# Seven Strassen products in place of eight for K, U, gate and up, over pairs of token tiles

## The edit

The four token tiles form two pairs, and the projections to K, U, gate and up are taken for a pair and 256 columns at a time. Two halves of the 512 input features by two tiles by two column blocks make a 2x2x2 product of blocks, computed as seven block products (six matmuls each) in the Winograd form of Strassen's scheme: the inputs are weight blocks, token blocks and sums of them. GpSimd makes the four weight sums and all low parts of weights; the token sums are made once per pair and, for the pair that is used second, kept in DRAM. Products 1, 5 share a PSUM bank, as do 3, 6 and 4, 7; ScalarE copies product 1 out, and VectorE forms the partial sums u2 and u3 and the blocks. V is projected first, tile by tile, as before. Then pair by pair come K, U, gate, up and down; q, u, v and the first pair's feed-forward result go through DRAM. Attention and its layernorm run between the groups of the second pair, and the output projection with the final multiplication comes last. Gate, up, K and U weights are loaded and split twice, once per pair.

```diff
+A11, A12, A22, S1, S2, S3, S4 = range(7)
+T2, T3, T1, T4 = range(4)
+N_PROD = 7
+BLOCK_11, BLOCK_12, BLOCK_21, BLOCK_22 = range(4)
+FIRST_PAIR = (2, 3, 0, 1)
...
+        def op_of(xb, xt, o):
+            return (xb[0][:, 0:2, :], two(xt, T2), two(xt, T3), two(xt, T1), xb[0][:, 2:4, :], two(xt, T4),
+                    xb[1][:, 2:4, :])[o]
...
     @block.gpsimd
+            def weight_sums(gamma):
+                c0, c1 = raw_of(gamma)[:, 0, :], raw_of(gamma)[:, 1, :]
+                pool.wait_ge(w_loaded[gamma % 2], 16 * (gamma // 2 + 1))
+                if gamma >= 1:
+                    pool.wait_ge(w_split, 4 * gamma)
+                pool.tensor_tensor(wsum[:, 0, :], c1[:, 0:OP], c1[:, OP:2 * OP], ALU.add).then_inc(s_sum, 1)
+                pool.tensor_tensor(wsum[:, 2, :], c0[:, 0:OP], c1[:, 0:OP], ALU.subtract).then_inc(s_sum, 1)
+                pool.wait_ge(s_sum, 4 * gamma + 1)
+                pool.tensor_tensor(wsum[:, 1, :], wsum[:, 0, :], c0[:, 0:OP], ALU.subtract).then_inc(s_sum, 1)
+                pool.wait_ge(s_sum, 4 * gamma + 3)
+                pool.tensor_tensor(wsum[:, 3, :], c0[:, OP:2 * OP], wsum[:, 1, :], ALU.subtract).then_inc(s_sum, 1)
+            def weight_los(gamma):
+                c0, c1 = raw_of(gamma)[:, 0, :], raw_of(gamma)[:, 1, :]
+                for n, (src, op, ops) in enumerate(((c0, A11, 2), (wsum[:, 0:2, :].rearrange("p a n -> p (a n)"), S1, 2),
+                                                    (wsum[:, 2:4, :].rearrange("p a n -> p (a n)"), S3, 2),
+                                                    (c1[:, OP:2 * OP], A22, 1))):
+                    pool.wait_ge(w_hi, 4 * gamma + n + 1)
+                    pool.tensor_tensor(wop(wop_lo, gamma, op, ops), src, f32(wop(wop_hi, gamma, op, ops)), ALU.subtract)\
+                        .then_inc(w_split, 1)
+            def token_sums(p):
+                n = 4 * (1 - p)
+                pool.wait_ge(x_copied, 2 * NB * (2 - p))
+                if p == 0:
+                    pool.wait_ge(ops_stored, 16 * N_PROD)
+                b11, b21, b12, b22 = (two(ra, o) for o in range(4))
+                pool.tensor_tensor(two(rb, T1), b12, b11, ALU.subtract).then_inc(t_sum, 1)
+                pool.tensor_tensor(two(rb, T3), b22, b12, ALU.subtract).then_inc(t_sum, 1)
+                pool.wait_ge(t_sum, n + 1)
+                pool.tensor_tensor(two(rb, T2), b22, two(rb, T1), ALU.subtract).then_inc(t_sum, 1)
+                pool.wait_ge(t_sum, n + 3)
+                pool.tensor_tensor(two(rb, T4), b21, two(rb, T2), ALU.subtract).then_inc(t_sum, 1)
...
+            power(0)
+            weight_sums(0)
+            power(1)
+            weight_los(0)
+            power(2)
+            token_sums(1)
+            power(3)
+            weights(1)
+            token_sums(0)
+            for p in range(2):
+                if p == 1:
+                    for o in (3, 5):
+                        pool.wait_ge(op_hi, o + 1)
+                        pool.tensor_tensor(op_of(xb_lo, xt_lo, o), two(ra, o % 4), f32(op_of(xb_hi, xt_hi, o)),
+                                           ALU.subtract).then_inc(op_split_pool, 1)
+                    weights(group(p, 1))
+                for j in range(2, GATE0 + 2):
+                    weights(group(p, j))
+                down_los(NCP * p)
+                weights(gate(p, 1))
+                for c in range(1, NCP):
+                    weights(up(p, c))
+                    if not (p == 1 and c == NCP - 1):
+                        weights(gate(p, c + 1))
...
     @block.scalar
+            def weight_his(gamma):
+                if gamma > LAST:
+                    return
+                c0, c1 = raw_of(gamma)[:, 0, :], raw_of(gamma)[:, 1, :]
+                before = gamma - 2
+                act.wait_ge(w_loaded[gamma % 2], 16 * (gamma // 2 + 1))
+                if before >= 0:
+                    act.wait_ge(prod_done, prods(before, 5))
+                act.activation(wop(wop_hi, gamma, A11, 2), c0, ACT.Copy).then_inc(w_hi, 1)
+                act.wait_ge(s_sum, 4 * gamma + 3)
+                act.activation(wop(wop_hi, gamma, S1, 2), wsum[:, 0:2, :].rearrange("p a n -> p (a n)"), ACT.Copy)\
+                   .then_inc(w_hi, 1)
+                if before >= 0:
+                    act.wait_ge(prod_done, prods(before))
+                act.wait_ge(s_sum, 4 * gamma + 4)
+                act.activation(wop(wop_hi, gamma, S3, 2), wsum[:, 2:4, :].rearrange("p a n -> p (a n)"), ACT.Copy)\
+                   .then_inc(w_hi, 1)
+                act.activation(wop(wop_hi, gamma, A22, 1), c1[:, OP:2 * OP], ACT.Copy).then_inc(w_hi, 1)
+            def x_parts(i):
+                j = i % 2
+                if i >= 2:
+                    act.wait_ge(v_ready, NB * (i - 1))
+                    act.wait_ge(t_sum, 4)
+                    act.wait_ge(ops_stored, 16 * 3)
+                for b in range(NB):
+                    tokens = slice(b * P, (b + 1) * P)
+                    act.wait_ge(tr_ready, NB * i + b + 1)
+                    act.activation(half_of(ra, j)[:, :, tokens], bank[b][:, :].rearrange("p (k n) -> p k n", k=NK),
+                                   ACT.Copy).then_inc(x_copied, 1)
+                    act.wait_ge(x_copied, NB * i + b + 1)
+                    act.activation(xb_hi[j][:, :, tokens], half_of(ra, j)[:, :, tokens], ACT.Copy).then_inc(x_hi, 1)
...
+            def snapshot(gamma):
+                act.wait_ge(prod_done, prods(gamma, 1))
+                if gamma >= 1:
+                    act.wait_ge(u2_done, gamma)
+                act.activation(p1[:, :], bank[BA][:, :], ACT.Copy).then_inc(p1_done, 1)
+            def gate_silus(gamma):
+                def in_place(i, done):
+                    act.wait_ge(done, gamma + 1)
+                    act.activation(g[:, i, :], g[:, i, :], ACT.Silu).then_inc(gate_done, 1)
+                in_place(BLOCK_22, c22_done)
+                act.wait_ge(prod_done, prods(gamma, 5))
+                act.activation(g[:, BLOCK_11, :], bank[BA][:, :], ACT.Silu).then_inc(c11_done, 1)
+                in_place(BLOCK_21, c21_done)
+                in_place(BLOCK_12, c12_done)
+            def h_his(C, gamma):
+                if C >= 1:
+                    act.wait_ge(f_ready, 8 * C)
+                def rounded(i, done, n):
+                    act.wait_ge(done, n)
+                    act.activation(h_hi[:, i, :], hb[:, i, :], ACT.Copy).then_inc(h_rounded, 1)
+                rounded(BLOCK_22, h_done, 3 * C + 1)
+                rounded(BLOCK_11, c11_done, gamma + 1)
+                rounded(BLOCK_21, h_done, 3 * C + 2)
+                rounded(BLOCK_12, h_done, 3 * C + 3)
...
+                for c in range(1, NCP):
+                    C = NCP * p + c
+                    weight_his(up(p, c))
+                    snapshot(gate(p, c))
+                    gate_silus(gate(p, c))
+                    if p == 1 and c == NCP - 1:
+                        wo_his(range(0, NK - 1))
+                    else:
+                        weight_his(gate(p, c + 1))
+                    if p == 1 and c % 2 == 0:
+                        zgs(c // 2 - 1)
+                    down_his(C)
+                    snapshot(up(p, c))
+                    if p == 1 and c == NCP - 1:
+                        wo_his(range(NK - 1, NK))
+                        y_his(0)
+                    h_his(C, up(p, c))
...
     @block.vector
+            def u_sums(gamma):
+                dve.wait_ge(p1_done, gamma + 1)
+                dve.wait_ge(prod_done, prods(gamma, 2))
+                dve.tensor_tensor(u2[:, :], bank[BB][:, :], p1[:, :], ALU.add).then_inc(u2_done, 1)
+                dve.wait_ge(u2_done, gamma + 1)
+                dve.wait_ge(prod_done, prods(gamma, 3))
+                dve.tensor_tensor(u3[:, :], bank[BD][:, :], u2[:, :], ALU.add).then_inc(u3_done, 1)
+            def c22(gamma, dst, bias=None):
+                dve.wait_ge(u3_done, gamma + 1)
+                dve.wait_ge(prod_done, prods(gamma, 4))
+                block_sum(dst, BC, u3, bias).then_inc(c22_done, 1)
+            def c21(gamma, dst, bias=None):
+                dve.wait_ge(prod_done, prods(gamma, 6))
+                block_sum(dst, BD, u2, bias).then_inc(c21_done, 1)
+            def c12(gamma, dst, bias=None):
+                dve.wait_ge(prod_done, prods(gamma, 7))
+                block_sum(dst, BC, u2, bias).then_inc(c12_done, 1)
+            def block_sum(dst, psum, u, bias):
+                if bias is None:
+                    return dve.tensor_tensor(dst, bank[psum][:, :], u[:, :], ALU.add)
+                return dve.scalar_tensor_tensor(out=dst, in0=bank[psum][:, :], scalar=bias, in1=u[:, :],
+                                                op0=ALU.add, op1=ALU.add)
...
+            def gate_blocks(gamma):
+                c22(gamma, g[:, BLOCK_22, :])
+                c21(gamma, g[:, BLOCK_21, :])
+                c12(gamma, g[:, BLOCK_12, :])
...
```

(208 more changed lines are left out.)

1014 lines of the change are left out of this document (610 added, 404 removed).

## The computation

```python
xn = _layernorm(x)
q = k = elu(xn @ Wqk + bqk)                 # 512 x 512, heads of 32
v = silu(xn @ Wv + bv);  u = silu(xn @ Wu + bu)
kv = einsum('bhnd,bhne->bhde', k, v)        # over all 2048 tokens
out = einsum('bhnd,bhde->bhne', q, kv)
s = (u * (_layernorm(out) * ln_g + ln_b)) @ Wo + bo
gate, up = xn @ w_gate.T, xn @ w_up.T       # hidden width 2048
g = silu((silu(gate) * up) @ w_down.T)
return x + s * g
```

## Baseline

| | |
|---|---|
| time, median of 3 runs | 781.77 us (781.37 to 782.09) |
| profiled execution, span | 780.4 us, 9751 instructions |
| PE (TensorE matmul) busy | 758.4 us, 97%, 3578 instructions |
| PEld (weight load) busy | 635.8 us, 81% |
| DVE (VectorE) busy | 422.1 us, 54%, 713 instructions |
| ACT (ScalarE) busy | 210.9 us, 27%, 345 instructions |
| POOL (GpSimd) busy | 40.1 us, 5%, 32 instructions |
| mean granted TensorE clock | 0.989 of full speed |
| chain of waits that ended last | PE 77%, issue 18%, DVE 3%, ACT 1%, DMA 1% |
| DMA | 44.53 MB, mean 57 GB/s |

### One profiled run, no edit

One profiled execution on the slowest core, in us unless ns is written; L12 is line 12 of the kernel. 1 busy time (PEld: TensorE's weight loads), 2 busy tenths in 40 slices (PEclk: granted clock), 3 DMA queues, 4 the chain that ended last, 5 costly groups with the idle time before them and its releaser, 6 DMA issues.

```text
span 780.4 us, 9751 instructions
## 1 busy us (share of the span) xinstructions
PE 758.4 (97%) x3578; PEld 635.8 (81%) x3578; DVE 422.1 (54%) x713; ACT 210.9 (27%) x345; POOL 40.1 (5%) x32
## 2 busy tenths in 40 slices
PE   7999999999999999999999999999999999999982
PEld 7888888888888888888888888888888888888861
DVE  6765764544452455455454554545546455464597
ACT  3434344432642221212211222122221222112232
POOL 1000000002100000000000000000000000000065
PEclk9999999999999999999999999999999999999995
DMA  6544523111000000001000010000100101020343
GB/s 202 189 162 145 177 108 95 55 55 54 14 27 14 28 14 28 27 22 32 13 27 27 15 39 13 27 27 14 40 13 27 27 13 40 13 81 1 108 156 114
DMA packets 24208, 44.53 MB, mean 57 GB/s; under 512 B 2560, under 2 KB 2560, under 8 KB 24192
## 3 DMA queue, kind: packets, MB, share of 16 engines
q1 hardware_dynamic: 22608, 41.17, 16.2%
q10 hardware_dynamic: 1584, 3.15, 1.1%
HBM read 25.44 MB, written 4.19 MB: 38 GB/s over the span
## 4 chain that ended last, share of the span: by engine, by line
PE 77%; issue 18%; DVE 3%; ACT 1%; DMA 1%; POOL 0%; SPq 0%; DVEq 0%; POOLq 0%
PE bank L570 25%; PE bank L571 25%; PE bank L572 25%; PE bank L659 1%; DVE kf L168 1%; PE bank L669 1%; DMA nat<-in_x 1%; ACT kf L382 0%; DVE kf L163 0%; DVE nat L430 0%; DVE kf L537 0%; DVE cur_lo L530 0%; ACT cur_hi L366 0%; DVE tmp L525 0%; DVE stats L411 0%
## 5 line engine op out<-in xcount | busy, mean ns | idle before, releaser
L570 PE MATMUL bank<-xn_hi,region_hi 128*128 128x512 f32 (+1 forms) x560 | 218.2, 390 | 0.0
L572 PE MATMUL bank<-xn_hi,region_lo 128*128 128x512 f32 (+1 forms) x560 | 217.9, 389 | 0.0
L571 PE MATMUL bank<-xn_lo,region_hi 128*128 128x512 f32 (+1 forms) x560 | 217.9, 389 | 0.0
L570 PE MATMUL bank<-cur_hi,region_hi 128*128 128x512 f32 x400 | 157.5, 394 | 4.4 <-DVE kf L537 4.4
L537 DVE TENSOR_TENSOR kf<-kf,bank 128x512 f32<-128x512 f32 x256 | 158.5, 679 | 1.8 <-PE bank L572 1.8
L572 PE MATMUL bank<-cur_hi,region_lo 128*128 128x512 f32 x400 | 156.6, 392 | 0.0
L571 PE MATMUL bank<-cur_lo,region_hi 128*128 128x512 f32 x400 | 156.6, 392 | 0.0
L525 DVE TENSOR_TENSOR tmp<-tmp,bank 128x512 f32<-128x512 f32 x64 | 44.0, 687 | 175.5 <-PE bank L572 175.5
L572 PEld LDWEIGHTS bank<-xn_hi,region_lo 128*128 128x128 f32 x560 | 105.1, 188 | 21.8
L570 PEld LDWEIGHTS bank<-xn_hi,region_hi 128*128 128x128 f32 x560 | 105.1, 188 | 21.7
L571 PEld LDWEIGHTS bank<-xn_lo,region_hi 128*128 128x128 f32 x560 | 105.1, 188 | 21.6
(11 more groups left out here) (64 smaller groups left out, 461.0 us busy)
## 6 DMA issues: line engine op xcount, KB each, us to landing
nat<-in_x SPq DMA_DIRECT2D x16, 256.0 KB, 5.9
xn_hi<-cur_hi SPq DMA_DIRECT2D x4, 1024.0 KB, 4.6
xn_lo<-cur_lo SPq DMA_DIRECT2D x4, 1024.0 KB, 7.5
stage<-in_wg SPq DMA_DIRECT2D x16, 256.0 KB, 2.7
stage<-in_wup SPq DMA_DIRECT2D x16, 256.0 KB, 2.6
stage<-in_wd SPq DMA_DIRECT2D x16, 256.0 KB, 2.6
outT<-kf SPq DMA_DIRECT2D x16, 256.0 KB, 2.3
kf<-kcur ACTq DMA_DIRECT2D x3, 1024.0 KB, 4.7
```

Source lines behind the costliest of these rows:

```text
L570: pe.matmul(out, w[0], a[0], start=first, stop=False)
L571: pe.matmul(out, w[0], a[1], start=False, stop=False)
L572: return pe.matmul(out, w[1], a[0], start=False, stop=last)
```

## Forecast, written ahead of the run

The prediction took TensorE to bound the kernel nearly everywhere: 782 us, less 54 for matmuls, less 10 at the end, plus 28 for added waits, gives 746 us, range 728 to 766 us.

## Timing with the edit

The kernel now needs 2.0% more time.

The changed kernel takes 797.62 us (median, 797.08 to 798.14); the kernel before, run beside it, 781.57 us (beside the experiments it took 781.46 and 781.71 us). The ratio is 1.0201, 95% interval 1.0187 to 1.0215: 2% slower, where 746 us had been forecast.

The account below looks back on a forecast made before the run.

Parts of the forecast that it names:

- four terms: Waits added in the feed-forward (8 to 15 us), before the first group (10 to 12), in ten groups (5), between pairs (3).
- "Some 5 us" for the groups of K, U and the first gates: Ten groups of K, U and first gates: about 8 us of GpSimd each for 9.5 us of TensorE, some 5 us lost.
- The token sums, 10 to 12 us: Before the first group, two sets of 8 GpSimd pieces (12 to 14 us) stand in the path, costing 10 to 12 us.
- The feed-forward bound by TensorE, 8 to 15 us lost: Feed-forward: other engines' work fits beside TensorE; 0.5 to 1 us lost per pair of chunks, 8 to 15 us in all.
- The row that VectorE does not slow where it reads PSUM: Earlier measurement used for new VectorE work: operations reading PSUM take 0.62 us each beside GpSimd, so GpSimd does not slow them.
- 240 x 0.227 us all on the path: K, U, gate and up: 240 of 1920 matmuls go, at 0.226 us each, saving 54 us, all on the path.
- The end, 10 us less: Kernel end: the output projection comes last and what follows it is short, so about 10 us less.
- The way to slower that was named: In each of 40 groups, GpSimd or the chain product, sum, block sum, high part lags 1.8 us: 72 us; slower 0.07.
- the change of pairs: Between the first and second pair of token tiles: 3 us lost.

## Afterwards

### Why the prediction was wrong

The change was expected to save 54 us of matmuls and some 10 us at the end, and to lose 28 us in waits of the new form (its four terms for them add to 26 to 35 us): 746 us. It measured 797.6 us, 16 us slower than before.

- **The main cause.** Seven products for eight pay, but the frame around them, all that the new form adds, costs more. With the removed product put back (240 matmuls, as many as before) the kernel took 831.9 us, 50.4 us above the kernel before, and leaving it out gave back 34.3 us. Two things that stand between the products are worth 32.1 us of the changed kernel's 797.6: the token sums (sums of token blocks on GpSimd) and the elu of K. With seven eighths of both left out it took 765.5 us, which is 2.1% faster than before; of the token sums alone 786.9 us, of the elu alone 776.4 us.
- **"Some 5 us" for the groups of K, U and the first gates: the step that failed.** It was sized by GpSimd's work in a group, 8 us against 9.5 us of TensorE. But ScalarE and VectorE take their work in order, and the elu of a K group (eight operations of 0.62 us on ScalarE, with a table load of 1.3 us ahead of the first exp in a pair, then four on VectorE in 4.6 us) stood ahead of the copy and the sums that the next group's fifth to seventh product wait for. Six such waits held TensorE 14.2 us in the two pairs together. With seven eighths of the elu left out the kernel took 776.4 us, 21.2 us less; in that run TensorE also had 13 us less of busy time at the lower clock. Moving the first elu behind the next group's sums gave 795.5 us: the waits went on to the next group. Two more things stood there that no run took away alone: the second pair's last U group waited 5.7 us for the store of the group before, which took 12.7 us to land; and beside GpSimd's weight work each set of four elu operations took 4.6 us on VectorE in place of 2.5, up to 8.5 us of the six waits. The prediction had the row for that, VectorE slowed to 1.7 us an operation where both engines read SBUF alone, but counted only that most of the new VectorE work reads PSUM; the elu does not.
- **The clock was not in the sum.** All terms were counted at the full level (2.4 GHz). After each longer wait the trace shows TensorE at 1.2 GHz for some microseconds: 43.0 us of its busy time, against 5.5 before. A matmul starts every 0.43 us there in place of 0.227, so 47% of the difference, 17.6 us, is the price, and most of the waits in the sum should have carried it.
- **The token sums, 10 to 12 us.** Leaving most of them out gave 10.8 us, as forecast, but the stage that the term stood for lost about twice that: up to the end of the wait for the second set, at 91.2 us, TensorE was idle 23.7 us against 4.0 at the start of the kernel before, and 9.4 us of its work ran at the lower level, worth 4.4 us: 24 us in all. The sums also held the layernorm of the third tile, which took 10.0 us beside them in place of 2.5, and with them short the store of the pair's operands to DRAM holds the copies, 4.3 us.
- **The feed-forward bound by TensorE, 8 to 15 us lost: right where it can be read alone.** In the first pair a pair of chunks took 30.5 us against 29.9 us of matmuls, 0.57 us lost where 0.5 to 1 was said; VectorE had 17.5 us of work in it and GpSimd 17.2 us. Over 14 such pairs that would be 8 us; in the second pair attention's matmuls lie between the chunks. The row that VectorE does not slow where it reads PSUM was thin (its four operations ran beside GpSimd only for the last 1.0 of 2.5 us), but it held: the block sums took 674 to 693 ns throughout.
- **240 x 0.227 us all on the path.** Not quite. Put back, the 240 matmuls cost 34.3 of 54.4 us; in the stages of K and U more than half of their time was not felt, since TensorE waits there in any case.
- **The end, 10 us less: near.** The kernel before waited 4.4 us ahead of its last down product and ran 13.2 us behind its last matmul; the changed one waits 4.4 us for the last hidden block and 1.5 us for the parts of y, and runs 4.0 us behind its last matmul. By the two traces TensorE's idle time there fell by about 8 us.
- **The way to slower that was named** was a delay of 1.8 us in each of the 40 groups, for 790 us. The time was near it by luck, the mechanism was another: in the first pair's feed-forward a steady group lost under 0.3 us, and most of the loss sits at the start and in the eight groups of K and U.

Counted by stage from the two traces, as idle time plus 47% of the work at the lower level, less the same before (an estimate), the new form lost 24 us up to 91.2 us, 32 us in the groups of K, U and the first gates, 5 us at the change of pairs and 5 us in the rest of the feed-forward, and gained 8 us at the end. With 11 us more of TensorE's busy time, not broken down, and 54 us of matmuls saved, that is the 15 us between the two profiled executions. Against the forecast the groups of K, U and the first gates are 27 us off, the start 13 us.

What stays open: the matmuls alone would have given 781.5 - 54.4 = 727.1 us, and with most of the token sums and the elu left out the kernel still took 765.5 us, 38 us more. The trace of that kernel shows waits of 6.8 us for the U store, 4.4 and 2.4 us at the start, 3.2 us at the change of pairs, 4.4 and 1.5 us before and in the output projection, and 20.1 us of TensorE's busy time at the lower level; none of these was taken away by itself.

### What to carry to other kernels

When a change removes matmuls from a kernel that TensorE bounds, price the stages that are not steady as closely as the steady loop: write down, for ScalarE and VectorE, what stands ahead of the operation that the next product waits for, not how busy the engine is. Add to the waits of TensorE what the work at the lower clock behind them loses. And to learn what the removed work is worth where it was, put it back into the new kernel: one run splits the gain from the cost of the frame (here 20 of the 54 us put back only filled waits or were otherwise not felt).

### What the runs showed of the hardware

VectorE's layernorm, a tensor_scalar from SBUF to SBUF in float32, and GpSimd's tensor_tensor take turns by whole instructions. Four operations of the layernorm took 10.0 us beside four GpSimd instructions of 2.3 to 2.5 us, and 3.5 us, 0.9 each, beside pieces a quarter as long. The Trainium skill says the same on its page "SBUF — State Buffer", section "Who interferes with whom": the two share a port pair that is locked for a whole instruction, and tensor_scalar can use the locking form; the trace agrees, with 10.0 against 3.5 us. Cutting the other engine's instructions shortened the wait, at 11.9 us for the four sums in place of 9.8 us; the kernel's time stayed the same, 796.6 against 797.6 us.

The elu on VectorE, which reads two SBUF operands, is slowed too. In the run that moved the first elu, four operations took 2.49 us from 112.21 us on, when GpSimd was idle, and 4.53 us from 123.34 us on, beside its weight splits and sums; a sum of 128x256 on GpSimd took 0.73 us with VectorE on PSUM and 1.17 us beside the elu. GpSimd there (start, us, operation):

```profile
111.45 0.73 POOL L420 TENSOR_TENSOR wsum<-raw,wsum 128x256 f32<-128x256 f32 x1
...
126.15 1.17 POOL L416 TENSOR_TENSOR wsum<-raw 128x256 f32<-128x256 f32 x1
```

Block sums of VectorE that read one operand from PSUM took 674 to 693 ns throughout the changed kernel.
